# A fused two-layer expert block on one NeuronCore: the second part of six down products contracts over 128 partitions in place of 48

## The chip, the cores and the metric

The kernel runs on one core of a Trainium2 chip. The metric is the time of one execution on the device in microseconds (us); the time before is the median of three runs. Besides, one execution was recorded by the hardware profiler, and all rows below are of that one.

## The reference

There are 1024 tokens of width 256. Layer 0 mixes each group of tokens with a subject's matrix, routes every token to 2 of 8 experts (with a capacity of 320 assignments for each expert) and adds the result. Layer 1 does the same kind of work with a large gated block with adapters, a shared expert and 2 further stages. What matters here is layer 0's expert:

```
g = silu(einsum('nh,eih->eni', xf, Wg))      # i = 176 hidden units
u = einsum('nh,eih->eni', xf, Wu)
out_e = einsum('eni,ehi->enh', g * u, Wd)    # the down product: contraction over i = 176
y = einsum('ne,enh->nh', comb, out_e)
```

The contraction of the down product over 176 hidden units doesn't fit the 128 partitions, so it is done in two parts, of 128 units and of 48.

## The kernel before, in words

Of layer 0's eight experts, two are computed densely for all tokens (`gate_up` and `down` with stage `L0`), and six ("slot experts", `ES` = 6) only for the 320 tokens routed to each. The tokens of a slot expert are gathered by GpSimd, turned on TensorE (`q_turn_in`, L1525), split into a high and a low part by ScalarE and VectorE, and go through `q_gate_up` (18 matmuls, three for each pair of operands, recorded at L1455 to L1457, 320 columns each). ScalarE and VectorE form silu(g) * u. Units 0 to 127 of it go to `q_hA`, and units 128 to 175 to partitions 64 to 111 of `q_hC` (`REST_AT` = 64, `I_REST` = 48); GpSimd fills both with zeros once, before the first expert (L580), and VectorE writes the 48 partitions alone afterwards (L1110).

`q_down` then forms the output rows. An expert has three products of 128 tokens each (the third one is shared with its neighbour), and each product is two fp32 matmuls into the same place of PSUM, L1558 with 128 partitions and L1559 with 48. An fp32 matmul is recorded as two passes, each with its own weight load, so `q_down` is 12 passes of 256 columns. ScalarE (L762) and VectorE (L1116) copy the outputs to SBUF, and GpSimd scatters them to DRAM (L592).

The order of the work on TensorE is written by hand (L1669 to L1675): for q = 0 to 5, `q_gate_up(q)`, then `q_turn_in(q+1)`, then `q_down(q-1)`, and `q_down(5)` at the end. Behind it stand the dense experts' down products (`down(L0, 0, 0, s)`, L1455 to L1457 with output `y`), the third dense chunk, and `add_rows` (L1573), which adds the scattered rows that SyncE's queue loads back (L504) and that ScalarE, GpSimd and VectorE weight (L766, L617, L1155).

The weights of the second part lie in `q_dn`, 128 partitions by 512 columns, loaded whole (L482). On the host the array for it is made of zeros, and rows 64 to 111 of its second half are filled:

```
w0s = np.zeros((ES, P, Q_GU + Q_DN), np.float32)
w0s[:, REST_AT:REST_AT + I_REST, Q_GU + H:] = d0[ED:, P:]
```

In the last stage of the kernel, `late_down` (L1904) has fp32 matmuls of the same 256 columns, first with 64 partitions (from partition 64) and then with 128, and L1923 has more of them with 128.

Of the kernel before, what the change touches and what calls it, by code (L numbers as in the profile page):

```python
# [15 lines left out]
P = 128  # L16
H = 256
# [49 lines left out]
I_REST = I_EXP - P  # L67
REST_AT = P // 2
# [44 lines left out]
def build(nc, d):  # L113
    with ExitStack() as ctx:
# [79 lines left out]
        q_hA, q_hC = (q_hA0, q_hA1), (q_hC0, q_hC1)  # L194
# [112 lines left out]
        at = np.cumsum([0, NT * LOGIT1, NT * E1, E1, ROUTE_N])  # L307
# [1142 lines left out]
        def _(pe):  # L1450
            T = nc.tensor
# [92 lines left out]

            def q_down(q):
                b, of = q % 2, q_dn[q % 3]
                rest = slice(REST_AT, REST_AT + I_REST)
                pe.wait_ge(q_hid, 2 * q + 2)
                pe.wait_ge(q_dw[q % 3], 16 * (q // 3 + 1))
                if q:  # L1550
                    pe.wait_ge(q_o2, q)
                else:
                    pe.wait_ge(s_sprS, 4)
                if b == 0 and q:
                    pe.wait_ge(q_o1, q // 2)

                def product(ps, at, start, stop):
                    T.matmul(ps, q_hA[b][:, at:at + P], of[:, 0:H], start=start, stop=False)  # L1558
                    return T.matmul(ps, q_hC[b][rest, at:at + P], of[rest, H:2 * H], start=False, stop=stop)  # L1559

                if b:
                    product(q_out1_ps, 0, False, True).then_inc(q_dn1, 1)
                for n in range(2):
                    last = product(q_out2_ps[:, n * H:(n + 1) * H], (b + n) * P, True, True)
                if not b:
                    last = product(q_out1_ps, 2 * P, True, False)
                last.then_inc(q_dn2, 1)
# [101 lines left out]
            for q in range(ES):  # L1669
                q_gate_up(q)  # L1670
                if q + 1 < ES:
                    q_turn_in(q + 1)
                if q:
                    q_down(q - 1)
            q_down(ES - 1)  # L1675
            pe.wait_ge(q_o1, ES // 2)
            pe.wait_ge(q_o2, ES)
# [346 lines left out]
```

## Time and profile before

| | before |
|---|---|
| median of three runs | 416.33 us |
| lowest, highest | 416.28, 421.64 us |
| the profiled execution's own time | 416.72 us |
| its span (first to last instruction) | 414.5 us |
| TensorE busy | 388.4 us (94% of the span) |
| VectorE, GpSimd, ScalarE busy | 55%, 47%, 35% |
| mean granted TensorE clock | 0.967 of full speed |
| L1558 and L1559 | 36 passes each |

Busy shares are averages over stages with different limits. The granted clock is 1.00 (2.4 GHz) or 0.50 (1.2 GHz); a value between the two is a stretch that holds both. The 2.2 us between the span and the profiled execution's time lie outside the recorded instructions.

### The profile page before, as it was taken

The numbers are of one execution on the slowest core, as the hardware profiler recorded it, in microseconds if no ns is written. First come the engines' busy times: TensorE is split into PE (matmuls) and PEld (weight loads), VectorE is DVE, ScalarE is ACT, GpSimd is POOL, SyncE is SP. The second block draws the span as 40 slices with busy tenths as digits, with TensorE's granted clock in tenths as the row PEclk, the third lists the DMA queues.
The fourth block names the chain that finished last, engine by engine and source line by source line (L and its number), as shares of the span: only waits on it lengthen the run. The fifth ranks groups of instructions, "written<-read, shape, count | busy, mean of one in ns | idle before, by whom it ended". The sixth has DMA issues, their size and how long they took to land.

```text
span 414.5 us, 6198 instructions
## 1 busy us (share of the span) xinstructions
PE 388.4 (94%) x1984; PEld 320.6 (77%) x1984; DVE 228.1 (55%) x526; ACT 146.0 (35%) x302; POOL 195.6 (47%) x183
## 2 busy tenths in 40 slices
PE   1997899999989999999999999999999999999996
PEld 1876776746768888888887878888999987889784
DVE  6885255304894122122125886786666664666457
ACT  1561434403435343343234452634222222232240
POOL 3543734435413544543331211786777777764400
PEclk9996999976999999999999899999999999999999
DMA  7957334313452333331011126763333333421184
GB/s 227 333 162 270 104 106 134 115 51 121 166 193 83 119 127 128 127 125 41 1 38 40 38 81 169 180 193 89 101 106 103 101 103 104 101 90 62 68 333 176
DMA packets 21988, 51.89 MB, mean 125 GB/s; under 512 B 3862, under 2 KB 9494, under 8 KB 21654
## 3 DMA queue, kind: packets, MB, share of 16 engines
q1 hardware_dynamic: 16006, 35.24, 25.6%
q0 software_dynamic: 5952, 16.26, 12.8%
q8 instruction: 18, 0.29, 0.3%
q14 instruction: 12, 0.10, 0.1%
HBM read 38.12 MB, written 13.37 MB: 124 GB/s over the span
## 4 chain that ended last, share of the span: by engine, by line
PE 76%; DVE 13%; DMA 4%; issue 3%; POOL 2%; ACT 1%; SPq 1%; DVEq 0%; POOLq 0%; ACTq 0%
PE gu L1455 11%; PE gu L1456 10%; PE gu L1457 10%; PE y L1827 9%; PE y L1455 3%; PE y L1456 3%; PE y L1457 3%; PE y L1559 3%; PE gu L1811 3%; PE gu L1807 3%; PE gu L1808 3%; PE y L1558 3%; PE gu L1760 2%; PE gu L1819 2%; DMA w_raw<-y_k 2%
## 5 line engine op out<-in xcount | busy, mean ns | idle before, releaser
L565 POOL TENSOR_TENSOR w_lo<-w_raw,w_hi 128x768 fp32r<-128x768 f32 (+3 forms) x26 | 34.4, 1341 | 74.9 <-ACT w_hi L676 70.0
L650 POOL DMA_INDIRECT y_k<-w_raw,put x47 | 46.2, 983 | 24.9 <-DVE w_raw L1374 15.7
L1455 PE MATMUL gu<-act_hi,w_hi 128*128 128x512 f32 x132 | 54.6, 414 | 0.8 <-DVE hid L998 0.8
L1456 PE MATMUL gu<-act_lo,w_hi 128*128 128x512 f32 x132 | 53.1, 402 | 0.0
L998 DVE TENSOR_TENSOR hid<-silu,gu 128x512 f32<-128x512 f32 x24 | 16.5, 686 | 66.3 <-PE gu L1457 66.2
L1827 PE MATMUL y<-w_dn,t_hidT 88*128 x188 | 49.0, 383 | 0.6 <-DVE t_hidT L1381 0.6
L1457 PE MATMUL gu<-act_hi,w_lo 128*128 128x512 f32 x124 | 49.5, 399 | 0.0
L891 ACT ACTIVATE silu<-gu 128x176 f32<-128x176 f32 x47 | 14.9, 317 | 77.7 <-PE gu L1811 77.7
L1827 PEld LDWEIGHTS y<-w_dn,t_hidT 88*128 88x128 f32 x188 | 32.0, 189 | 3.8 <-issue 0.9
L701 ACT ACTIVATE hid_hi<-hid 128x512 fp32r<-128x512 f32 x26 | 16.4, 632 | 50.5 <-DVE hid L998 47.4
L1807 PE MATMUL gu<-w_hi,xgT 128*128 x94 | 34.0, 363 | 0.0
L1455 PEld LDWEIGHTS gu<-act_hi,w_hi 128*128 128x128 f32 x132 | 25.9, 196 | 6.6 <-DVE hid L998 1.2
L692 ACT ACTIVATE silu<-gu 128x512 f32<-128x512 f32 x30 | 17.9, 596 | 36.8 <-PE gu L1457 36.8
L1808 PE MATMUL gu<-w_lo,xgT 128*128 x94 | 30.2, 322 | 0.0
L1456 PEld LDWEIGHTS gu<-act_lo,w_hi 128*128 128x128 f32 x132 | 25.9, 197 | 5.4
L1457 PEld LDWEIGHTS gu<-act_hi,w_lo 128*128 128x128 f32 x124 | 24.1, 195 | 5.5
L1368 DVE TENSOR_TENSOR hid<-silu,gu 128x176 f32<-128x176 f32 x47 | 15.8, 335 | 20.4 <-ACT silu L891 20.4
L1455 PE MATMUL gu<-lora_store,w_hi 128*128 128x512 f32 (+2 forms) x68 | 24.4, 359 | 2.3 <-DVE lora_store L1095 1.5
L1381 DVE COPY t_hidT<-gu 88x256 f32<-88x256 f32 x47 | 19.7, 420 | 12.2 <-PE gu L1819 12.1
L1455 PE MATMUL y<-hid_hi,w_hi 128*128 128x512 f32 x60 | 25.2, 420 | 1.2 <-issue 0.7
L592 POOL DMA_INDIRECT y_k<-w_dn,put x14 | 14.3, 1024 | 25.0 <-ACT w_dn L762 21.2
L1016 DVE TENSOR_TENSOR hid_lo<-hid,hid_hi 128x512 fp32r<-128x512 f32 x26 | 18.1, 697 | 13.5 <-ACT hid_hi L701 13.3
(300 smaller groups left out, 888.7 us busy)
## 6 DMA issues: line engine op xcount, KB each, us to landing
w_raw<-in_w_gu SPq DMA_DIRECT2D x16, 352.0 KB, 4.5
w_raw<-in_wc SPq DMA_DIRECT2D x8, 576.0 KB, 3.8
w_raw<-y_k SPq DMA_DIRECT2D x5, 512.0 KB, 6.4
w_hi_f<-in_w0s SPq DMA_DIRECT2D x6, 368.0 KB, 4.9
y_k<-hid SPq DMA_DIRECT2D x1, 2048.0 KB, 12.1
w_dn<-in_w_dn SPq DMA_DIRECT2D x1, 1936.0 KB
w_raw<-in_ws SPq DMA_DIRECT2D x5, 384.0 KB, 2.9
w_hi_f<-y_k SPq DMA_DIRECT2D x6, 256.0 KB, 3.9
```

The source lines that it names most:

```text
L565: nc.gpsimd.tensor_tensor(w_lo[par][:, w], w_raw[par][:, w], w_hi[par][:, w].bitcast(F32), ALU.subtract).then_inc(split, 1)
L650: nc.gpsimd.indirect_dma_start(d["y_k"], bass.IndirectOffsetOnAxis(ap=put[:, i:i + 1], axis=0), t_out[j], None).then_inc(s_y[j], 16)
L692: A.activation(silu[s][rows(tail)], gate, ACT.Silu).then_inc(s_silu, 1)
L998: V.tensor_tensor(out[rows(tail)], silu[s][rows(tail)], up[rows(tail)], ALU.mult).then_inc(s_prod, 1)
L1016: V.tensor_tensor(hid_lo[s][rows(tail)], src[rows(tail)], hid_hi[s][rows(tail)].bitcast(F32), ALU.subtract).then_inc(s_hl, 1)
L1381: V.tensor_copy(t_hidT[par][:].rearrange("p k n -> p (k n)"), hidT_ps[par]).then_inc(t_hTs, 1)
L1455: T.matmul(out, w[0], x[0], start=start, stop=False)
L1456: T.matmul(out, w[0], x[1], start=False, stop=False)
L1457: return T.matmul(out, w[1], x[0], start=False, stop=stop)
L1807: T.matmul(gu_ps[par], xgT_hi[par][:, k_part[k]], w_hi, start=k == 0, stop=False)
L1808: T.matmul(gu_ps[par], xgT_hi[par][:, k_part[k]], w_lo, start=False, stop=False)
L1827: last = T.matmul(out_ps[par], t_hidT[par][:, k], w1_dn[0:HALF_I, bass.ds((e * 2 + k) * H, H)], start=k == 0, stop=k == 1)
```

## The change

The second matmul of each product takes all 128 partitions of both operands. The operands' arrays, their loads and the instructions that fill them are as before. There are as many matmuls as before, with as many columns.

```
             def q_down(q):
                 b, of = q % 2, q_dn[q % 3]
-                rest = slice(REST_AT, REST_AT + I_REST)
                 pe.wait_ge(q_hid, 2 * q + 2)
 ...
                 def product(ps, at, start, stop):
                     T.matmul(ps, q_hA[b][:, at:at + P], of[:, 0:H], start=start, stop=False)
-                    return T.matmul(ps, q_hC[b][rest, at:at + P], of[rest, H:2 * H], start=False, stop=stop)
+                    return T.matmul(ps, q_hC[b][:, at:at + P], of[:, H:2 * H], start=False, stop=stop)
```

## Rows read from the trace of the kernel before

**Rows 1.** The page, chain that ended last: shares of the span by engine.

```profile
PE 76%; DVE 13%; DMA 4%; issue 3%; POOL 2%; ACT 1%; SPq 1%; DVEq 0%; POOLq 0%; ACTq 0%
```

**Rows 2.** Stage table: window, length, PE/PEld/DVE/ACT/POOL busy, granted clock, DMA.

```profile
87.00:95.00 8.00, 6.95 (x13) 3.04 (x13) 0.42 (x1) 0.88 (x3) 2.91 (x3) 0.51 0.14 49
95.00:100.00 5.00, 5.00 (x12) 3.94 (x13) 2.41 (x3) 1.34 (x3) 4.17 (x4) 0.50 0.15 54
```

**Rows 3.** Timeline (start us, duration us), TensorE, `q_down(0)` and the start of `q_gate_up(2)`.

```profile
55.69 0.60 PE L1558 MATMUL y<-w_hi_f,w_dn 128*128 128x256 f32 x2
56.21 0.70 PE L1559 MATMUL y<-w_hi_f,w_dn 48*128 48x256 f32 x2
...
59.35 0.42 PE L1455 MATMUL gu<-lora_store,w_hi 128*128 128x320 f32 x1
59.60 0.31 PE L1456 MATMUL gu<-lora_store,w_hi 128*128 128x320 f32 x1
59.75 0.31 PE L1457 MATMUL gu<-lora_store,w_hi 128*128 128x320 f32 x1
```

**Rows 4.** Timeline, TensorE, the last stage.

```profile
397.80 3.72 PE L1904 MATMUL y<-w_raw 64*128 64x256 f32 x16
401.45 3.72 PE L1904 MATMUL y<-w_raw,hid 128*128 128x256 f32 x16
405.25 5.42 PE L1923 MATMUL gu<-w_dn 128*128 128x256 f32 x24
```

**Rows 5.** Timeline, TensorE, `q_down(4)`, `q_down(5)` and what follows.

```profile
82.81 0.59 PE L1558 MATMUL y<-w_hi_f,w_dn 128*128 128x256 f32 x2
...
85.84 0.70 PE L1559 MATMUL y<-w_hi_f,w_dn 48*128 48x256 f32 x2
87.31 1.19 PE L1558 MATMUL y<-w_raw,w_dn 128*128 128x256 f32 x2 [0.78 <-ACT w_dn L762]
...
93.03 1.22 PE L1559 MATMUL y<-w_raw,w_dn 48*128 48x256 f32 x2
94.99 0.76 PE L1455 MATMUL y<-hid_hi,w_hi 128*128 128x512 f32 x1 [0.73 <-issue]
```

**Rows 6.** Timeline, TensorE, dense gate-up's first two matmuls; a later `down` and what follows.

```profile
100.24 0.63 PE L1455 MATMUL gu<-act_hi,w_hi 128*128 128x512 f32 x1
100.67 0.43 PE L1456 MATMUL gu<-act_lo,w_hi 128*128 128x512 f32 x1
...
109.46 0.47 PE L1455 MATMUL y<-hid_hi,w_hi 128*128 128x512 f32 x1 [0.49 <-DVE hid_lo L1016]
...
112.34 2.84 PE L1573 MATMUL y<-cst,w_hi_f 128*128 128x128 f32 x24
```

**Rows 7.** Timeline, the 16 passes of L1490; windows of 1 us (PE busy, clock, DMA).

```profile
19.28 5.15 PE L1490 MATMUL y<-w_dn,w_raw 128*128 128x256 f32 x16
...
22.00:23.00 1.00, 1.00 (x6) 0.88 0.00 0
...
87.00:88.00 1.00, 0.69 (x2) 0.54 0.00 0
```

**Rows 8.** Timeline, TensorE and VectorE: `q_down(2)` starts; low parts of turned rows.

```profile
69.57 0.60 PE L1558 MATMUL y<-w_raw,w_dn 128*128 128x256 f32 x2
...
57.66 0.28 DVE L1099 TENSOR_TENSOR lora_store<-y,lora_store 128x128 fp32r<-128x128 f32 x1
...
71.55 0.28 DVE L1099 TENSOR_TENSOR lora_store<-y,lora_store 128x128 fp32r<-128x128 f32 x1
```

**Rows 9.** Timeline, SyncE's queue, GpSimd and VectorE: the loaded rows and their sums.

```profile
99.24 2.71 SPq L504 DMA_DIRECT2D w_hi_f<-y_k  x6
...
108.04 1.19 POOL L617 TENSOR_SCALAR w_raw<-w_raw,r_w 128x256 f32<-128x256 f32 x1 [0.40 <-DMA w_raw<-y_k]
...
110.34 4.01 DVE L1155 SCALAR_TENSOR_TENSOR w_hi_f<-w_hi_f,r_w 128x256 f32<-128x256 f32 x6
```

**Rows 10.** Stage table near 230 us, columns as in rows 2.

```profile
230.00:235.00 5.00, 5.00 (x19) 4.12 (x19) 3.52 (x27) 0.60 (x1) 1.73 (x2) 0.66 0.24 79
```

More of the change, by code:

```diff
@@ L1546, in q_down @@
                 b, of = q % 2, q_dn[q % 3]
-                rest = slice(REST_AT, REST_AT + I_REST)
                 pe.wait_ge(q_hid, 2 * q + 2)
@@ L1558, in product @@
                     T.matmul(ps, q_hA[b][:, at:at + P], of[:, 0:H], start=start, stop=False)
-                    return T.matmul(ps, q_hC[b][rest, at:at + P], of[rest, H:2 * H], start=False, stop=stop)
+                    return T.matmul(ps, q_hC[b][:, at:at + P], of[:, H:2 * H], start=False, stop=stop)
                 if b:
```

## The prediction

> **What bounds the kernel now.** I read the chain of waits first: TensorE holds 76% of it [rows 1], so what TensorE spends in `q_down` can only be worth something if `q_down` is in that chain. The chain runs through all six of them: from one `q_down` to the next gate-up TensorE goes without a stop, and only stops for 0.78 us before `q_down(5)` and for 0.73 us behind it [rows 5]. Second, I read the stage table for the clock: it is 1.00 in the first five `q_down`s, but 0.51 from 87 to 95 us and 0.50 from 95 to 100 [rows 2]. So the last `q_down` and the dense down products behind it run at 1.2 GHz although the engine hardly rests. Third, I read the timeline of one `q_down` for the step from matmul to matmul.
>
> **The change, part by part: the step between matmuls.** In `q_down(0)` L1559 first starts at 56.21 and the next gate-up matmul at 59.35, and five matmuls take that time: (59.35 - 56.21) / 5 = 0.628 us for a matmul of two passes [rows 3]. The same operation of the same columns runs in the last stage without alternating between partition sets: L1923 has 24 passes, the last of which begins 5.42 - 0.38 = 5.04 us after the first (0.38 being the recorded length of such a pass), so 5.04 / 23 = 0.219 us a pass and 0.438 a matmul [rows 4]. What differs? Not the number of partitions: L1904 with 64 partitions steps by (3.72 - 0.38) / 15 = 0.223 us, and so does L1904 with 128 [rows 4]. Not that two matmuls add into the same PSUM place: L1923 adds four in a row. It is the change from one set of partitions to another at each matmul: 0.628 - 0.438 = 0.19 us, of which some 0.1 us is a weight load that can't be fetched ahead. The load is seen at the exit: behind the last L1559 the step from L1455 to L1456 is 0.25 us, and the next one 0.15 [rows 3], so 0.10 us is lost there too. After the change all 12 passes and their neighbours use 128 partitions, and no such change is left.
>
> The new `q_down` takes 12 x 0.219 = 2.63 us in place of 59.35 - 55.69 = 3.66 [rows 3]: 1.03 saved, and 0.10 at the exit, 1.13 in all. For q = 0 to 3, which are followed by a gate-up: 4.5 us. `q_down(4)` is followed by the stop: it ends at 85.84 + 0.70 = 86.54 now, and would at 82.81 + 11 x 0.219 + 0.38 = 85.60, 0.94 us earlier [rows 5]. First term: **5.4 us**. The value for a pass is taken from L1923, the nearest row. The ends: 0.213 (a step no faster than its 256 columns in two clocks of 2.4 GHz each) would give 0.4 us more over the 60 passes; that every load stays uncovered, 0.219 + 0.10 = 0.32, would take the whole gain (a rival below).
>
> **Can the others follow?** A shorter `q_down` helps only if the next gate-up's operands are there. The tightest are the even experts, whose turned rows come in three pieces. For `q_gate_up(2)` VectorE is done at 57.66 + 0.28 = 57.94, and TensorE would want to begin at 55.69 + 2.63 = 58.32; for `q_gate_up(4)`, with both engines moved alike by what was saved before, 71.83 stands against 69.57 + 2.63 = 72.20 [rows 3, 8]. 0.37 us of cover is left in both; past it each further saving would turn into a wait. VectorE and ScalarE start their work of a round on the end of a `q_down`, so they move with it. I cost the following at nothing.
>
> **The clock.** Before the fall at 87.1 us [rows 7] the engine did a `q_down` with its changes of partition set and then stood for 0.78 us. The half clock then lasted through `q_down(5)`, the second stop and the dense down products, up to the first gate-up matmul, which still steps by 0.43 us at 100.24 [rows 2, 6]. Two rows say what the same products do without the changes. At full clock, L1904 and L1923 run for 13 us at 1.00 [rows 4]. And at half clock the 16 passes of L1490, 128 partitions all, begin at 19.28, and the clock is back at full speed within 22 to 23 us [rows 7], while `q_down(5)` with its changes got no such rise in 7 us. So I expect that with dense passes on both sides of the stop the clock stays at 1.00. Then `q_down(5)`, now from 87.31 to 93.03 + 1.22 = 94.25, takes 0.10 (the first load) + 11 x 0.219 + 0.38 = 2.89 us: 6.94 - 2.89 = **4.05 us** saved [rows 5]. The dense down products behind it, now 100.24 - 94.99 = 5.25 us for 12 matmuls, take 112.34 - 109.46 = 2.88 as the later 12 do at full clock: **2.4 us**, and the first gate-up matmul gives another 0.43 - 0.23 = **0.2 us** [rows 5, 6]. The bounds of this part: the clock falls as before. Then `q_down(5)` takes 12 x 0.427 (twice 0.213) + 0.2 = 5.3 us and saves 1.6, and the rest nothing.
>
> **Does it reach the end?** Behind this stage VectorE sums the loaded rows from 110.34 us on (L1155), 16.1 us after `q_down(5)`'s end, and this is in the chain. With the dense stage 2.6 us shorter it would start at 13.5 us behind that end. What it needs then: the sums take 0.67 us each, the last is due at 13.5 + 7 x 0.67 = 18.2, and the last loaded rows are weighted by GpSimd from 108.04 to 109.23, which is 15.0 behind the end [rows 9]. The loads begin (99.24) when the last scatter has landed, and its two GpSimd scatters hang on `q_down(5)` itself; GpSimd's queue may put them 0.2 us further behind, as it still has the third scatter of the pair before them. 3 us of cover remain, so nothing is charged. After it the order on TensorE is fixed and its sources are released by its own progress, so the gain is carried to the end, except for the clock's other half-speed stretch.
>
> **The sum.** 5.4 + 4.05 + 2.4 + 0.2 = 12.1 us. The profiled execution's 416.72 us (span 414.5) becomes 404.6; the median of the runs, 416.33, lies 0.4 below the profiled one, so 404.2 us is my number.
>
> **Rivals.** *The clock falls at the stop anyway.* For it: the two stops of 0.78 and 0.73 us move closer together, with 2.9 us between their inner ends in place of 6.9. Against it: [rows 7], by which dense products even raise the clock. The gain is 5.4 + 1.6 = 7.0 us, so 409.3 us; if the clock rises again early, as for L1490, some 2 us less, 407. Chance 0.17.
>
> *The next engine binds.* The turned rows or the weights' low parts come late by more than the 0.37 us of cover, at each gate-up. If half of the 4.5 us of the first four goes into such waits, the time is 406.5. Chance 0.07.
>
> *The loads of one partition set do not overlap.* This is the rival that ends slower. Today two neighbouring matmuls use different partition sets; tomorrow all use the same. If a load could only be fetched ahead when its partitions differ from those of the running matmul, each pass would cost 0.219 + 0.10 = 0.32 us, 12 of them 3.84 against 3.66 + 0.10 now: five `q_down`s at full clock lose about 0.1 us each. `q_down(5)` at half clock would take 12 x (0.427 + 0.20) = 7.5 against 6.94, and the clock would go as it does now: 1.1 us in all, 417.4. It decides from a step of 0.31 us a pass on. Against it stands L1923 with one set and 0.219 [rows 4]. Chance 0.03. The Trainium skill ("TensorE: Matmul & The Clock Gate", Part 3, row/col tiling) says just this: weight loads overlap running matmuls only where the row group differs. By that rule the change would bring nothing or a small loss; this case's trace disagrees, with its 0.219 us for passes that all take 128 rows.
>
> *It is not the partition set.* The 0.19 us belongs to something else that L1558 and L1559 keep, such as the alternation between two operand tiles. Then the time stays at 416.3. Against it: the exit's 0.10 us too appears only where 48 partitions meet 128. Chance 0.05.
>
> **How the numbers follow.** The forecast (404.2, give or take 2) has 0.68. The range of 401.5 to 409.8 us reaches from 0.4 us of faster passes and about 2 us for a change of the clock's other half-speed stretch near 230 us [rows 10], which may fall away or grow as the work meets it at another moment, up to the case of the fallen clock. It leaves out the two cases without gain and tails, together 0.2 or less. A difference of 2% (8.3 us, down to 408.0) is about what a measurement of this kernel can tell from no change. Faster by over 2%: the forecast, the binding engine and a small part of the fallen clock, 0.77; within 2%: 0.21; slower by over 2%: 0.02.
>
> **What the profile after would show.** Right: L1558 and L1559 step by 0.44 us; L1455 to L1456 behind them by 0.15; the clock is 1.00 between `q_down(4)` and the dense gate-up; `q_down(5)` takes under 3 us. Wrong in the step: 0.63 stays, or 0.65 comes. Wrong in the clock: values of 0.5 behind `q_down(4)`. Wrong in the following: idle time before L1455 that VectorE's L1099 or L1120 ends. Wrong in the end: TensorE waits longer before L1573, or the clock near 230 us has a longer half-speed stretch.

## The result and the profile after

The changed kernel takes 406.03 us (median of 10 runs, 404.37 to 408.69) against 417.89 us for the kernel before in the same comparison (10 runs, 416.28 to 421.64). The ratio is 0.972, with a 95% interval of 0.968 to 0.976: faster, by 10 to 13 us. The profiled execution took 406.72 us, with a span of 404.4 us (before: 416.72 and 414.5) and a mean granted clock of 0.983.

The first view is the timeline of `q_down(0)` after the change; the columns are start, duration, engine, line, and the matmul's operands. L1557 is what was L1558, and L1558 what was L1559.

```profile
57.97 0.60 PE L1557 MATMUL y<-w_hi_f,w_dn 128*128 128x256 f32 x2
58.40 0.59 PE L1558 MATMUL y<-w_hi_f,w_dn 128*128 128x256 f32 x2
58.84 0.59 PE L1557 MATMUL y<-w_hi_f,w_dn 128*128 128x256 f32 x2
...
60.37 0.50 PE L1455 MATMUL gu<-lora_store,w_hi 128*128 128x320 f32 x1
60.72 0.30 PE L1456 MATMUL gu<-lora_store,w_hi 128*128 128x320 f32 x1
60.85 0.31 PE L1457 MATMUL gu<-lora_store,w_hi 128*128 128x320 f32 x1
```

The step from matmul to matmul is 0.43 us where it was 0.63 [rows 3]. From the first pass to L1457 it is 60.85 - 57.97 = 2.88 us in place of 59.75 - 55.69 = 4.06: 1.18 us for one `q_down` and its exit. (The start of the first L1455 is recorded 0.24 us behind a matmul of two passes, so the exit is read from L1457.)

The weight loads (PEld, the same columns) show where the time went. Before:

```profile
56.21 0.29 PEld L1559 LDWEIGHTS y<-w_hi_f,w_dn 48*128 48x128 f32 x2 [0.33 <-issue]
56.84 0.30 PEld L1558 LDWEIGHTS y<-w_hi_f,w_dn 128*128 128x128 f32 x2 [0.33 <-issue]
```

And after:

```profile
58.19 0.41 PEld L1558 LDWEIGHTS y<-w_hi_f,w_dn 128*128 128x128 f32 x2
58.62 0.41 PEld L1557 LDWEIGHTS y<-w_hi_f,w_dn 128*128 128x128 f32 x2
```

Before, no load ran for 0.33 us ahead of each change of the partition set, and the load began with its own matmul (56.21 and 56.84 for both). After, each load begins 0.21 us ahead of its matmul (58.19 for 58.40), beside the one before it, and the 0.33 us are gone.

The second view is the same kernel's timeline around the two stops, which answers to [rows 5] and [rows 6].

```profile
80.40 0.59 PE L1557 MATMUL y<-w_hi_f,w_dn 128*128 128x256 f32 x2
...
83.93 0.67 PE L1557 MATMUL y<-w_raw,w_dn 128*128 128x256 f32 x2 [0.78 <-ACT w_dn L762]
84.43 0.59 PE L1558 MATMUL y<-w_raw,w_dn 128*128 128x256 f32 x2
...
87.49 0.47 PE L1455 MATMUL y<-hid_hi,w_hi 128*128 128x512 f32 x1 [0.73 <-issue]
...
90.32 0.39 PE L1455 MATMUL gu<-act_hi,w_hi 128*128 128x512 f32 x1
...
102.12 2.97 PE L1572 MATMUL y<-cst,w_hi_f 128*128 128x128 f32 x24
```

Both stops are as long as before. `q_down(5)` lasts 2.8 us in place of 6.9, and the dense down products 2.83 in place of 5.25: both run at full clock now. The stage table of the changed kernel (window, length, busy time of PE, PEld, DVE, ACT, POOL, granted clock, DMA) says the same against [rows 2]:

```profile
80.00:87.00 7.00, 5.98 (x28) 4.68 (x26) 1.18 (x3) 1.24 (x3) 3.31 (x4) 1.00 0.18 64
87.00:95.00 8.00, 7.51 (x33) 6.14 (x34) 6.15 (x6) 3.37 (x7) 5.54 (x5) 1.00 0.43 142
```

Put side by side, the two traces differ as follows (each row from one start to the next, us):

| from the start of ... to the start of ... | before | after | difference |
|---|---|---|---|
| the span - `q_down(0)` | 55.69 | 57.97 | +2.28 |
| `q_down(0)` - `q_down(4)` | 27.12 | 22.43 | -4.69 |
| `q_down(4)` - `q_down(5)` | 4.50 | 3.53 | -0.97 |
| `q_down(5)` - dense down products | 7.68 | 3.56 | -4.12 |
| dense down products - dense gate-up | 5.25 | 2.83 | -2.42 |
| dense gate-up - `add_rows` (L1573, now L1572) | 12.10 | 11.80 | -0.30 |
| `add_rows` - layer 1's router (L1481, 18 columns) | 114.78 | 116.50 | +1.72 |
| router - last group of L1827 (now L1826) | 160.57 | 158.76 | -1.81 |
| that group - end of the span | 26.81 | 27.02 | +0.21 |
| sum | 414.5 | 404.4 | -10.1 |

The slot experts' stage with the dense down products, from `q_down(0)` to the dense gate-up, gave 44.55 - 32.35 = 12.2 us. Ahead of the changed code 2.3 us were lost in this pair of traces, most of it by the clock. TensorE's first matmuls (L1471, passes of 128 columns) step by 0.213 us up to 12.0 us before and up to 16.0 us after, and by 0.112 us from there: both executions start at half clock, the one after for longer. (The record of the clock begins only with this rise; the windows ahead of it read 1.00.) The two differences near the router are the clock as well. The one-microsecond windows of the changed kernel (PE busy, clock, DMA) show two of the places:

```profile
25.00:26.00 1.00, 1.00 (x3) 0.50 0.00 0
...
109.00:110.00 1.00, 1.00 (x4) 0.50 1.00 386
```

L1490 runs at half clock for 5 us here, up to 26.3 us, where it was back at full speed within 22 to 23 us before [rows 7]; the next half-speed stretch is shorter in return (36.5 to 39.9 us, before 32.5 to 39.3). There is a new one from 108 to 111 us, and the one near 230 us of [rows 10] is gone. So one trace of each kernel can't say how much of 12.2 us is the change's.

### The profile page after: what moved, and what is told of

Read it like the earlier page. It is cut to its first block, busy times and chain, and to the rows that moved or that the text cites. A ratio compares the mean times of both kernels' runs of the same rounds, so it can differ in the third digit from the quotient of the medians.

```text
span 404.4 us, 6198 instructions
## 1 busy us (share of the span) xinstructions
PE 377.7 (93%) x1984; PEld 321.9 (80%) x1984; DVE 229.4 (57%) x526; ACT 146.0 (36%) x302; POOL 198.0 (49%) x183
## 4 chain that ended last, share of the span: by engine, by line
PE 75%; DVE 12%; DMA 5%; issue 3%; POOL 3%; ACT 1%; SPq 1%; DVEq 0%; POOLq 0%; ACTq 0%
PE gu L1455 10%; PE gu L1457 10%; PE gu L1456 10%; PE y L1826 9%; PE y L1455 4%; PE y L1456 3%; PE y L1457 3%; PE gu L1810 3%; PE gu L1806 3%; PE gu L1807 3%; PE gu L1759 2%; PE gu L1818 2%; DMA w_raw<-y_k 2%; PE y L1557 2%; PE gu L1481 2%
## 5 line engine op out<-in xcount | busy, mean ns | idle before, releaser
L1455 PE MATMUL gu<-act_hi,w_hi 128*128 128x512 f32 x132 | 53.2, 403 | 0.8 <-DVE hid L998 0.8
L1456 PE MATMUL gu<-act_lo,w_hi 128*128 128x512 f32 x132 | 52.1, 395 | 0.0
L1826 PE MATMUL y<-w_dn,t_hidT 88*128 x188 | 49.0, 384 | 0.6 <-DVE t_hidT L1381 0.6
L1457 PE MATMUL gu<-act_hi,w_lo 128*128 128x512 f32 x124 | 48.7, 392 | 0.0
L1826 PEld LDWEIGHTS y<-w_dn,t_hidT 88*128 88x128 f32 x188 | 32.0, 189 | 3.9 <-issue 0.9
L1455 PEld LDWEIGHTS gu<-act_hi,w_hi 128*128 128x128 f32 x132 | 25.2, 191 | 6.4 <-DVE hid L998 1.2
L1456 PEld LDWEIGHTS gu<-act_lo,w_hi 128*128 128x128 f32 x132 | 25.1, 190 | 5.2
L1457 PEld LDWEIGHTS gu<-act_hi,w_lo 128*128 128x128 f32 x124 | 23.6, 190 | 5.2
L1455 PE MATMUL gu<-lora_store,w_hi 128*128 128x512 f32 (+2 forms) x68 | 24.8, 364 | 2.4 <-DVE lora_store L1095 1.5
L1455 PE MATMUL y<-hid_hi,w_hi 128*128 128x512 f32 x60 | 24.2, 403 | 1.2 <-issue 0.7
L1374 DVE COPY w_raw<-y 128x256 f32<-128x256 f32 x47 | 19.5, 415 | 7.9 <-DMA y_k<-w_raw,put 6.9
## 6 DMA issues: line engine op xcount, KB each, us to landing
y_k<-hid SPq DMA_DIRECT2D x1, 2048.0 KB, 12.7
```

The costliest lines, as they stand in the source:

```text
L1374: V.tensor_copy(t_out[j], out_ps[j % 2]).then_inc(t_put, 1)
L1455: T.matmul(out, w[0], x[0], start=start, stop=False)
L1456: T.matmul(out, w[0], x[1], start=False, stop=False)
L1457: return T.matmul(out, w[1], x[0], start=False, stop=stop)
L1826: last = T.matmul(out_ps[par], t_hidT[par][:, k], w1_dn[0:HALF_I, bass.ds((e * 2 + k) * H, H)], start=k == 0, stop=k == 1)
```

## The experiments

All times are medians; "stage" is the time from the first pass of `q_down(0)` to the first dense gate-up matmul in the traced execution, and is free of what the clock does elsewhere.

| kernel | partitions of the second part in `q_down` 0-3 / 4 / 5 | stage, us | clock in the stage | time, us |
|---|---|---|---|---|
| before | 48 / 48 / 48 | 44.55 | half from 87.1, 13.7 us | 417.89 |
| before, traced again | the same | 43.24, 44.53, 43.28 | half from 90.6, 90.3, 91.1 | 418.55, 419.76, 420.52 (one each) |
| 64 rows | 64 / 64 / 64 | 39.01 | full | 415.39 (one) |
| after | 128 / 128 / 128 | 32.35 | full | 406.03 |
| after, again | the same | 32.35 | full | 404.27 |
| only `q_down(4)` | 48 / 128 / 48 | 39.56 | half from 93.0, 3.4 us | 412.24 |
| all but `q_down(4)` | 128 / 48 / 128 | 33.34 | full | 408.63 |
| the same, again | the same | 33.34 | full | 407.98 (one) |
| only `q_down(5)` | 48 / 48 / 128 | 39.72 | half from 89.3, 3.4 us | 412.33 |
| grouped | 48, two changes a `q_down` | 34.33 | full | 407.62 |
| first stop filled | 48 / 48 / 48 | 38.20 | full | 412.29 |
| both stops filled | 128 / 128 / 128 | 30.73 | full | 403.69 |

The kernel before took 418.76 us beside the kernels with 64 rows, only `q_down(4)`, all but `q_down(4)` and only `q_down(5)`, and 418.79 us beside the grouped, the filled and the repeated changed kernel. The ratios to it, with their 95% intervals, are 0.986 (0.980 to 0.993) for only `q_down(4)`, 0.977 (0.971 to 0.983) for all but `q_down(4)`, 0.985 (0.976 to 0.993) for only `q_down(5)`, whose four times go from 410.54 to 417.32 us, and 0.985 (0.979 to 0.991) for the first stop filled: all faster, but none surely by 2%.

**The number of rows or the change of the set.** 64 rows in place of 48:

```
-                rest = slice(REST_AT, REST_AT + I_REST)
+                rest = slice(REST_AT, P)
```

> The kernel before, with the second part of each down product on partitions 64 to 127 (64 rows) in place of 64 to 111 (48 rows). Theory 'change of partition set': the set still differs from the first part's, so the step between matmuls stays at 0.63 us in q_down(0) to q_down(4), and the time is that of before within 0.5%. Rival 'number of rows' (the array is paced by how few rows it holds): the step would move from 0.63 towards 0.44 us, by a fifth of the way (16 of 80 added rows), to about 0.59.

The timeline of `q_down(0)` with 64 rows:

```profile
56.95 0.70 PE L1559 MATMUL y<-w_hi_f,w_dn 64*128 64x256 f32 x2
57.57 0.70 PE L1558 MATMUL y<-w_hi_f,w_dn 128*128 128x256 f32 x2
58.20 0.70 PE L1559 MATMUL y<-w_hi_f,w_dn 64*128 64x256 f32 x2
```

The step is 0.63 us, as with 48 rows, so 16 rows more change nothing. The trace brought a surprise besides: the work ahead of the first stop was as before but for those rows, the stop was 0.78 us, and the clock stayed at 1.00:

```profile
87.00:95.00 8.00, 6.49 (x25) 3.78 (x24) 1.51 (x4) 2.65 (x5) 4.58 (x5) 1.00 0.18 66
```

The time is 415.39 us, 0.8% below the median of the kernel before where at most 0.5% was expected, but within its scatter (414.94 to 419.71), although the stage is 5.5 us shorter: this execution has its half-speed stretches elsewhere, near 225 to 231 and 351 to 355 us.

**What one change of the set costs, with 48 rows kept.** The three first parts, then the three second parts:

```
+                shared = 0 if b else 2 * P
+                first(q_out1_ps, shared, not b)
+                for n in range(2):
+                    first(q_out2_ps[:, n * H:(n + 1) * H], (b + n) * P, n == 0)
+                last = second(q_out1_ps, shared, bool(b))
                 if b:
-                    product(q_out1_ps, 0, False, True).then_inc(q_dn1, 1)
+                    last.then_inc(q_dn1, 1)
                 for n in range(2):
-                    last = product(q_out2_ps[:, n * H:(n + 1) * H], (b + n) * P, True, True)
-                if not b:
-                    last = product(q_out1_ps, 2 * P, True, False)
+                    last = second(q_out2_ps[:, n * H:(n + 1) * H], (b + n) * P, n == 1)
```

> The kernel before with 48 rows kept, but the six matmuls of each q_down in another order: the three first parts, then the three second parts, so the partition set changes twice in each q_down instead of six times. Theory 'each change costs 0.19 us': q_down(0) to (3) give 4 x 0.19 = 0.76 us each, q_down(4) the same, and with fewer changes before the stop the clock holds and q_down(5) and the dense products give some 6 us: 9 to 10 us faster. If the clock falls all the same: 5 us. Rival 'the cost belongs to the 48-row matmul itself': 18 of 36 matmuls are as before, no gain. Within the groups the step is 0.44 us by the theory, 48 rows included.

```profile
58.34 1.46 PE L1558 MATMUL y<-w_hi_f,w_dn 128*128 128x256 f32 x6
59.74 1.56 PE L1561 MATMUL y<-w_hi_f,w_dn 48*128 48x256 f32 x6
61.23 0.42 PE L1455 MATMUL gu<-lora_store,w_hi 128*128 128x320 f32 x1
```

From the first pass to L1455 it is 2.89 us in place of 3.66 [rows 3]: 0.77 for four changes fewer, 0.19 each, as forecast. Six passes of 48 rows in a row take (1.56 - 0.38 - 0.10) / 5 = 0.216 us each (0.10 for the first load, which waits), so the 48-row matmul itself costs no more than a full one: what costs is the change between the two. The clock held through the stage. The time, 407.62 us, is 0.975 of before (0.970 to 0.980), 11 us less where 9 to 10 were expected.

**Whether the clock is lost for what stands before the stop.** Three kernels change `q_down`s one by one. Only `q_down(4)`, all but `q_down(4)`, only `q_down(5)`:

```
-                rest = slice(REST_AT, REST_AT + I_REST)
+                rest = slice(0, P) if q == 4 else slice(REST_AT, REST_AT + I_REST)
```

> The kernel before with q_down(4) alone on 128 rows; the other five keep 48. Theory 'the clock is lost for what stands before the stop': q_down(4) gives 0.95 us, the clock is 1.00 at q_down(5)'s start, which with its changes at full clock takes 3.9 us in place of 6.9 (3.1 saved), and if the clock also holds over the second stop the dense down products give 2.6: 6.6 us in all; if it falls at the second stop instead, 4.0 us. Rival 'the clock's fall has nothing to do with q_down(4)' (it fell by the stop alone): 0.95 us, no more.

> The changed kernel with q_down(4) alone on 48 rows, so that the same work as before stands ahead of the first stop. Theory: the clock falls at the stop as before; the first four give 4.6 us; q_down(5) on 128 rows takes 5.3 us at half clock in place of 6.9 (1.6), and its dense passes bring the clock back sooner than before, at or before the dense down products (1 to 2.6): 7 to 9 us faster than before, 3 to 5 slower than the changed kernel. Rival 'stop alone': the clock behaves as in the changed kernel, 11 us faster than before.

> The kernel before with q_down(5) alone on 128 rows. Theory: the clock falls at the stop before it (q_down(4) is as before), but q_down(5)'s passes without changes raise it again sooner: 1.6 us for q_down(5) at half clock, and 1 to 2.6 us for the dense down products behind it if the clock is back by then: 2.6 to 4.2 us faster. Rival 'the clock rises only on the fp32r products': half clock up to the dense gate-up as before, 1.6 us or less.

The stage table of the three, in this order:

```profile
80.00:87.00 7.00, 7.00 (x35) 5.46 (x36) 1.55 (x4) 1.47 (x3) 2.91 (x3) 1.00 0.22 81
87.00:95.00 8.00, 6.49 (x20) 3.67 (x20) 1.48 (x3) 2.02 (x4) 3.99 (x5) 0.88 0.14 49
95.00:100.00 5.00, 5.00 (x20) 4.01 (x19) 2.97 (x2) 1.86 (x3) 3.55 (x3) 0.86 0.46 147
```

```profile
80.00:87.00 7.00, 6.22 (x26) 3.96 (x25) 1.26 (x3) 1.02 (x2) 2.55 (x3) 1.00 0.15 56
87.00:95.00 8.00, 7.27 (x32) 5.69 (x31) 5.12 (x5) 3.29 (x6) 6.29 (x6) 1.00 0.33 112
```

```profile
87.00:95.00 8.00, 6.49 (x20) 4.48 (x20) 0.54 (x2) 1.86 (x4) 3.02 (x4) 0.79 0.14 49
95.00:100.00 5.00, 5.00 (x23) 4.08 (x22) 4.12 (x4) 2.02 (x4) 4.61 (x4) 1.00 0.20 64
```

With only `q_down(4)` dense, the clock held at the first stop and fell at the second, behind `q_down(5)` with its changes, for 3.4 us. The time is 412.24 us against 418.76, so 6.5 us faster, where 4.0 were expected for a fall at the second stop. The stage gives 3.7 to 5.0 of it, by which trace of the kernel before it is set against. With only `q_down(5)` dense, the clock fell at the first stop and came back inside `q_down(5)`, after 3.4 us:

```profile
90.88 1.06 PE L1558 MATMUL y<-w_raw,w_dn 128*128 128x256 f32 x2
91.74 1.06 PE L1559 MATMUL y<-w_raw,w_dn 128*128 128x256 f32 x2
92.59 0.68 PE L1558 MATMUL y<-w_raw,w_dn 128*128 128x256 f32 x2
93.11 0.59 PE L1559 MATMUL y<-w_raw,w_dn 128*128 128x256 f32 x2
```

The step at half clock is 0.86 us, where it is 1.15 with changes. The clock came back, as expected, while dense passes ran; that they brought it back is not shown by this one trace. The time is 6.4 us below 418.76, more than the 2.6 to 4.2 expected; the stage gives 3.5 to 4.8 of it. With all but `q_down(4)` dense I expected a fall at the first stop, and there was none; the second trace of that kernel shows none either. This expectation failed, and its rival of 11 us came close: the time is 10.1 us below 418.76. `q_down(4)` with its changes and the stop behind it are not enough to lose the clock each time.

> All q_downs on 128 rows except q_down(4), traced once more; its first trace showed no fall behind q_down(4). If the fall there is a matter of the moment at which the work meets the clock's control, this trace can show it: the stage then takes 1.5 to 5 us more than the 33.3 of the first trace. If it doesn't, the fall needs more than q_down(4)'s changes.

Its stage is 33.34 us, the same to 0.01 us as in the first trace, 1.0 above the changed kernel, which is the 0.97 us of `q_down(4)` at full clock.

**The stop filled, with the changes kept.** The odd `q_down`s wait for the copied outputs only behind their shared product:

```
-                if q:
+                if q == 0:
+                    pe.wait_ge(s_sprS, 4)
+                elif b == 0:
                     pe.wait_ge(q_o2, q)
-                else:
-                    pe.wait_ge(s_sprS, 4)
-                if b == 0 and q:
                     pe.wait_ge(q_o1, q // 2)
...
                 if b:
                     product(q_out1_ps, 0, False, True).then_inc(q_dn1, 1)
+                    pe.wait_ge(q_o2, q)
```

> The kernel before with 48 rows, but each odd q_down waits for the copy of the last pair of outputs only after its shared product, which doesn't need it; so the stop of 0.78 us before q_down(5) is filled with 1.2 us of work. Theory 'changes and the stop together lose the clock': without the stop the clock holds at that place, as it did in the four q_downs before; the stop (0.78), q_down(5) (3.1) and perhaps the dense products (2.6) are gained: 4 to 6.5 us, unless the clock falls at the second stop. Rival 'the changes of set alone lose it after a time': the clock falls as before and 0.8 us or less is gained.

```profile
88.57 0.70 PE L1558 MATMUL y<-w_hi_f,w_dn 48*128 48x256 f32 x2
89.20 0.70 PE L1557 MATMUL y<-w_raw,w_dn 128*128 128x256 f32 x2
```

```profile
87.00:95.00 8.00, 7.27 (x26) 3.72 (x25) 1.21 (x3) 2.02 (x4) 3.70 (x4) 1.00 0.14 49
```

The first two lines are the last matmul of `q_down(4)` and the first of `q_down(5)`, which follows 0.63 us behind it; the third is of the stage table. The clock held in this trace: the 12 matmuls of `q_down(4)` and `q_down(5)` step by 0.63 us without a stop from 85.54 to 92.33, and the stage is 38.20 us, 0.8 less than with 64 rows, which is the stop. The time is 412.29 us, 6.5 below before, at the upper end of what was expected. "Changes of set alone lose the clock" is not what this trace shows, but it is one trace.

**How often the clock is lost.** The kernel before was traced three more times.

> The kernel before, unchanged, traced once more. Theory A: the fall of the clock behind q_down(4) is what the changes of partition set and the stop do in most executions; at least two of the three new traces of this kernel show a half clock between q_down(4) and the dense gate-up, and the stage from the first pass of q_down(0) to the first dense gate-up matmul takes 41 to 45 us. Theory B: it is one place among several, hit now and then; the stage takes 39.0 us where it isn't hit (as with 64 rows), and the half-speed time is found elsewhere (near 20, 37, 110, 230, 350 us).

> The kernel before, unchanged, a second further trace; the same two theories. In all traces of both kernels together, half-speed stretches between q_down(0) and the dense gate-up are expected only where q_downs have their changes of set, by both theories.

> The kernel before, unchanged, a third further trace; the same two theories.

All three fell, and in two of them not at the stop but 1.5 us into `q_down(5)`; the second at the stop's end. The stage table of the second of them:

```profile
87.00:95.00 8.00, 7.22 (x17) 3.26 (x18) 0.42 (x1) 0.60 (x1) 2.91 (x3) 0.70 0.13 48
95.00:100.00 5.00, 4.27 (x9) 2.54 (x10) 1.06 (x2) 1.42 (x3) 1.38 (x2) 0.50 0.05 20
```

So the kernel before loses the clock here in four traces of four, as theory A said. The 64-row kernel, which has the same steps, kept it in one of one; whether by its 16 rows more or by the moment is not shown.

**The changed kernel once more.**

> The changed kernel once more, unchanged, to see what of its profile repeats. Theory: the slot experts' stage (first pass of q_down(0) to the first dense gate-up matmul) takes 32.3 us in this trace too, and a clock of 1.00 throughout; what differs between executions are the half-speed stretches at other places (near 20, 37, 110 and 230 us), worth 1 to 3 us each. Rival: the stage itself scatters. Time 404 to 408.5 us.

The stage is 32.35 us again, with the clock at 1.00. The time is 404.27 us, 0.967 (0.963 to 0.971) of a before of 418.79.

**Both stops filled.** On top of the changed kernel, the wait of above, and the first dense down products wait for `q_down(5)`'s outputs only before their second half:

```
-            pe.wait_ge(q_o1, ES // 2)
-            pe.wait_ge(q_o2, ES)
             pe.wait_ge(q_hid, 2 * ES)
-            for s in range(2):
-                down(L0, 0, 0, s, start=True)
+            for s, free in ((0, (q_o2, ES)), (1, (q_o1, ES // 2))):
+                down(L0, 0, 0, s, start=True, before_last=free)
```

> The changed kernel, and both stops filled: the odd q_downs wait for the copied outputs after their shared product, and the first dense down products wait for q_down(5)'s outputs only before their second half. Theory: 0.78 + 0.73 us of stops go, everything behind moves ahead with them: 1.3 to 1.5 us faster than the changed kernel, 13.4 faster than before. Rival: the loads of the scattered rows, which hang on q_down(5)'s end, or the sums on VectorE become the end of the stage, and only the 0.78 us of the first stop are gained.

```profile
79.32 0.59 PE L1556 MATMUL y<-w_raw,w_dn 128*128 128x256 f32 x2
...
81.81 0.58 PE L1455 MATMUL y<-hid_hi,w_hi 128*128 128x512 f32 x1
...
85.03 0.39 PE L1455 MATMUL gu<-act_hi,w_hi 128*128 128x512 f32 x1
```

The stops are gone, and the stage is 30.73 us, 1.6 below the changed kernel. From the dense gate-up to `add_rows` it is 11.83 us (11.80 in the changed kernel), so neither the loads nor the sums took the gain back. The ratio is 0.9655 (0.961 to 0.970) against 0.967 for the changed kernel in the same comparison; medians 403.69 and 404.27 us. The stage's gain is sure from the trace, but the difference of the two times, 0.6 us, is smaller than what the clock's other stretches scatter, so I call this version at best slightly faster.

## Why the prediction was right, and where it was not

The forecast was 404.2 us in a range of 401.5 to 409.8; measured were 406.03 and, on another occasion, 404.27. As a gain it was 12.1 us; measured were 11.9 between the medians of ten runs each. That 404.2 and 404.27 agree so well is in part luck: the sum starts from 416.33 us, which is 1.6 below the median of ten.

**The step between matmuls.** 1.13 us for each of the first four was forecast, from 0.219 us for a pass; the trace gives 1.18, with 0.216 a pass. The first term, 5.4 us, came out as 4.69 + 0.97 = 5.7. The cause was named as the change from one set of partitions to the other, which the 64-row and the grouped kernel confirm with 0.63 us and 0.19 us, and the weight loads with the 0.33 us for which they stood. One sign can't be read as it was forecast: L1455 to L1456 behind the last L1558 is recorded as 0.35 us, not 0.15, as the first L1455 is recorded too early; L1456 starts 60.72 - 60.13 = 0.59 us behind L1558, which is 0.43 and 0.16.

**Can the others follow.** No wait came in place of what was removed. The cover forecast as 0.37 us is 0.34 in the trace: VectorE's last low part (L1099) for `q_gate_up(2)`,

```profile
59.94 0.28 DVE L1099 TENSOR_TENSOR lora_store<-y,lora_store 128x128 fp32r<-128x128 f32 x1
```

ends at 60.22 us, and `q_down(0)`'s last matmul makes room at 60.13 + 0.43 = 60.56. For `q_gate_up(4)` it is 71.76 against 72.10, 0.34 again.

**The clock.** `q_down(5)` gave 4.1 us (forecast 4.05), the dense down products 2.4 (2.4), the first gate-up matmuls the rest (0.2 forecast, 0.3 to `add_rows` measured). The sizes were right for this pair of traces, in which the clock fell as early as the first stop. In two of the three further traces of the kernel before it fell later, and by them the stage gains 10.9 us and not 12.2. The reason was stated too firmly: "before the fall the engine did a `q_down` with its changes and then stood" is a description of one trace, and `q_down(4)` with its changes and the same stop kept the clock in three others (64 rows once, all but `q_down(4)` twice). Nor do dense passes raise the clock as soon as [rows 7] suggest: the same 16 passes ran at half clock for 5 us in the trace after. What the runs do show is a matter of how often. Every execution comes with its span and mean clock, and 2 x span x (1 - clock) is its half-speed time, without what lies ahead of the clock's record (12 to 19 us). Over 22 executions of the kernel before, traced or timed beside the experiments, it is 26.3 us in the mean (17 to 31), over 18 of the changed one 12.9 us (10 to 20). A straight line through the times gives 0.38 and 0.40 us of time for a microsecond at half clock, and 408.4 and 400.6 us with none, each good to about 1 us. By that the mean gain, 418.5 - 405.8 = 12.7 us, is about 7.8 us of work and 4.9 of clock; by the stage alone (39.01 - 32.35 with the clock full in both) it is 6.7 of work, and 4.2 to 5.5 more where the clock is lost. The two agree as well as such a line can.

**What reached the end.** The VectorE sums and the loads behind the stage moved along with it: 12.10 and 11.80 us from gate-up to `add_rows`. SyncE's loads (L504) begin at 99.24 and at 91.73 us, 5.0 us behind `q_down(5)`'s end in both. The cover of 3 us held.

**What was mis-sized** is the term for the rest of the kernel, "about 2 us for a change of the clock's other half-speed stretch near 230 us". That stretch fell away in the trace after, which gave 1.8 us, but a new one of 3.4 us came at 108 us (+1.7), and the start took 2.3 us longer, where nothing is changed. There are some six such places in the traces and not one, and they move in each execution. The scatter also let the before of three runs, 416.33, come out 2 us below the mean over 22 (418.5).

**The rivals.** Uncovered loads of one set: each load of the changed kernel is covered, with a step of 0.216 us, so that rival is out for fp32 passes of 128 rows. With it goes, for such passes, the rule on row groups that the prediction quotes from the Trainium skill ("TensorE: Matmul & The Clock Gate", Part 3). "Not the partition set" named the alternation between two operand tiles. It fell with the changed kernel itself, which alternates between the same two tiles and steps by 0.43 us; the grouped kernel can't tell the two apart, as it groups both. The clock that falls anyway did not come in any of three traces with all 128 rows, though with `q_down(4)` alone on 128 it fell at the second stop.

**What stays open** is which combination loses the clock. In traces: all six `q_down`s with changes and both stops, it was lost in four of five (the fifth with 64 rows); with changes in `q_down(4)` alone, in none of two; in all but `q_down(5)`, in one of one; in all but `q_down(4)`, in one of one; with the first stop filled, none of one; no changes, none of three; two changes a `q_down`, none of one. More traces of each would be needed to tell a cause from the moment at which the work meets the clock's control.

## What to carry to other kernels

When a contraction doesn't fill the partitions and its matmuls alternate with full ones, pad it with zeros or group the matmuls by partition set: what cost here is each change of the set (0.19 us at 2.4 GHz, 0.29 at 1.2 GHz), not the number of rows. Look at the granted clock before you price a change on TensorE: here two fifths of the gain came from less time at half clock. And compare kernels over many executions and by stage, since single executions of the kernel before differ by up to 7 us (414.94 to 421.64), most of it, by the straight line above, through the places at which the clock falls.

## What was not expected of the hardware

- A half-speed stretch with dense fp32 passes ended after 3.4 us, inside `q_down(5)`; with changes of the partition set between the matmuls it lasted 10 to 14 us in four traces, until the dense fp32r products had run for some time. But dense fp32 passes are no sure way back: L1490's ran at half clock for 5 us in the trace after, in a stretch from 19.4 to 26.3 us.
- Nearly the same work with the same stop of 0.78 us lost the clock in four executions (48 rows) and kept it in another (64 rows), while the stage's time repeats to 0.01 us where the clock is full (32.35 and 32.35, 33.34 and 33.34).
- At half clock a change of the set costs 1.15 - 0.86 = 0.29 us, one and a half times its price at full clock.
